# A new order of the work in each unit, float32r scores for layer 1's maxima, and head norms as a power on GpSimd

**Profiler page.** The page is one execution under the profiler, slowest core; times in us unless marked ns, Lnnn a source line. Parts: engine busy times, 40 slices in busy tenths (PEclk is TensorE's granted clock), DMA queues, the critical chain, the costliest instruction groups (busy, mean ns, idle before and its releaser), DMA issues.

```text
span 363.1 us, 6367 instructions
## 1 busy us (share of the span) xinstructions
PE 311.1 (86%) x2561; PEld 208.5 (57%) x2561; DVE 197.4 (54%) x524; ACT 137.4 (38%) x244; POOL 79.8 (22%) x129
## 2 busy tenths in 40 slices
PE   0769998888899888798898898889888887999996
PEld 0625444454455554445665565556466554999995
DVE  1333245268435834157356745864686754697763
ACT  1121214333344344133454554455544453524430
POOL 2211035015921731131033104203310201120000
PEclk9995579899999999699999999999999998999999
DMA  7950041000300000000000000000000000000000
GB/s 181 361 182 0 0 158 79 0 2 1 94 24 2 3 2 2 2 2 2 2 0 2 0 2 1 2 2 1 2 0 2 2 0 3 0 13 18 31 31 29
DMA packets 8190, 11.21 MB, mean 31 GB/s; under 512 B 1496, under 2 KB 7008, under 8 KB 8032
## 3 DMA queue, kind: packets, MB, share of 16 engines
q1 hardware_dynamic: 7456, 10.70, 9.1%
q10 hardware_dynamic: 704, 0.08, 0.2%
HBM read 9.72 MB, written 1.06 MB: 30 GB/s over the span
## 4 chain that ended last, share of the span: by engine, by line
PE 78%; DVE 9%; ACT 6%; issue 3%; DMA 2%; SPq 0%; DVEq 0%
PE ps L944 17%; PE ps L895 11%; PE ps L976 7%; PE ps L901 7%; PE ps L991 7%; PE ps L1087 7%; PE ps L1101 7%; PE ps L1019 4%; PE ps L967 3%; PE ps L935 3%; DVE stack L659 3%; DVE m L656 2%; DMA w_ada_sb<-in_w_adaT 2%; ACT raw L432 1%; PE ps L998 1%
## 5 line engine op out<-in xcount | busy, mean ns | idle before, releaser
L461 ACT ACTIVATE prob<-ps 128x768 f32<-128x768 f32 (+1 forms) x64 | 55.2, 914 | 69.4 <-PE ps L976 69.4
L944 PE MATMUL ps<-qk 32*128 32x256 f32 (+1 forms) x512 | 69.7, 392 | 1.5 <-DVE stack L659 1.5
L656 DVE TENSOR_REDUCE m<-ps 128x3 f32<-128x384 f32 x64 | 32.7, 553 | 64.3 <-PE ps L944 64.2
L659 DVE TENSOR_REDUCE stack<-ps 128x2 f32<-128x512 f32 x64 | 41.3, 687 | 36.7 <-PE ps L944 36.2
L944 PEld LDWEIGHTS ps<-qk 32*128 32x128 f32 x512 | 41.0, 195 | 22.5 <-issue 21.2
L901 PE MATMUL ps<-ident,stack 128*128 128x128 f32 x168 | 28.6, 289 | 24.6 <-ACT raw L432 5.8
L901 PEld LDWEIGHTS ps<-ident,stack 128*128 128x128 f32 x168 | 18.9, 145 | 38.6 <-issue 28.0
L976 PE MATMUL ps<-q,qk 32*128 32x256 f32 (+1 forms) x512 | 39.8, 387 | 0.5 <-ACT q L455 0.5
L294 POOL TENSOR_SCALAR var_eps<-mv 128x2 f32<-128x2 f32 x12 | 2.7, 229 | 145.8 <-DVE mv L598 145.8
L976 PEld LDWEIGHTS ps<-q,qk 32*128 32x128 f32 x512 | 28.6, 197 | 8.2 <-issue 6.0
L991 PE MATMUL ps<-prob,vaug 128*32 128x256 f32 (+1 forms) x512 | 31.4, 363 | 1.9 <-DVE o L677 1.9
(11 more groups left out here) (116 smaller groups left out, 506.4 us busy)
## 6 DMA issues: line engine op xcount, KB each, us to landing
w_ada_sb<-in_w_ada1T SPq DMA_DIRECT2D x1, 1536.0 KB, 9.7
w_ada_sb<-in_wfc1T SPq DMA_DIRECT2D x1, 1024.0 KB, 5.3
gamma<-gamma_dram SPq DMA_DIRECT2D x1, 1024.0 KB, 6.7
w_ada_sb<-in_wfc2T SPq DMA_DIRECT2D x1, 1024.0 KB, 5.3
out<-xs SPq DMA_DIRECT2D x4, 256.0 KB, 2.1
wqkv_sb<-in_wqkvT SPq DMA_DIRECT2D x2, 384.0 KB, 9.4
xs<-in_x SPq DMA_DIRECT2D x2, 256.0 KB, 4.5
w_ada_sb<-in_w_adaT SPq DMA_DIRECT2D x1, 512.0 KB, 5.8
```

The lines of the kernel that those rows point to most:

```text
L461: nc.scalar.activation(prob[:, g % 2, 2 * a:2 * a + 2, 0:cols], ps[:, TB + 2 * a:TB + 2 * a + 2, 0:cols], ACT.Exp, scale=scale).then_inc(e ...
L656: nc.vector.tensor_reduce(m3[:, j, :], ps[:, SB + use % 2, 0:3 * P].rearrange("p (s k) -> p s k", s=3), AX.X, ALU.max, negate=True).then_i ...
L659: nc.vector.tensor_reduce(stack[:, k % 2, :, GROUP * g + j, D], ps[:, SB + use % 2, :].rearrange("p (t k) -> p t k", t=NT), AX.X, ALU.max, ...
L944: last = mm(ps[:, bank, col:col + keys], qk[slot(j), 2 * g, t * P:(t + 1) * P], qk[slot(j), key_at(k, g), 0:keys], start=not opened, stop= ...
```

**Starting point.**

| | us |
|---|---|
| three runs | 361.34, 371.89, 368.16 (median 368.16) |
| the profiled execution, its span | 364.87, 363.1 |
| TensorE matmul busy | 311.1 (86%) |
| TensorE weight loads busy (overlap matmuls) | 208.5 (57%) |
| VectorE busy | 197.4 (54%) |
| ScalarE busy | 137.4 (38%) |
| GpSimd busy | 79.8 (22%) |

**Reference program.**

```python
# layer 0 (adaptive layer norm -> h)
q = rope(h @ Wq.T); c = h @ Wkd.T; k = rope(c @ Wku.T); v = c @ Wvu.T      # 4 key heads for 16 query heads
attn = softmax(where(sparse_mask, -inf, q @ k.T / 4))
x = x + (attn @ v) @ Wo.T
# layer 1 (adaptive layer norm -> xin)
q, k, v = split(xin @ Wqkv.T + concat(q_bias, 0, v_bias))
qn = q / maximum(norm(q), 1e-12) * sm                                      # per head, over 16 elements
kn = k / maximum(norm(k), 1e-12)
p = softmax(qn @ kn.T + attn_bias)                                         # attn_bias is all zeros here
x = x + ((p @ v) @ Wproj.T + bproj) * gamma1
h = gelu_tanh((ln(x) * (scale2 + 1) + shift2) @ Wfc1.T + bfc1)
x = x + (h @ Wfc2.T + bfc2) * gamma2
```

**Modification.** The work in a unit is put in another order on TensorE, ScalarE and VectorE (`xb_order` follows). Layer 1's `scores`, used for the maxima alone, read float32r copies of queries and keys (`qr`); `scores_T` still reads the float32 keys, so each fill in layer 1 is copied twice on ScalarE. The inverse square root of the head norms becomes three GpSimd instructions, one of them a power, and the Newton steps on VectorE go. The start of the MLP is interleaved differently with the end of the last unit. Some buffers share memory.

```diff
@@ layer 1's fills on ScalarE, and the scores on TensorE
 def take_late_fill(n, f):
     act.wait_ge(fill_written, fills_until(n, f))
     if layer(n) == 1:
-        dst = qk[:, 2 * f:2 * f + 2, :]
+        nc.scalar.activation(qr[:, 2 * f:2 * f + 2, :], ps[:, TB + f, :].rearrange("p (a t) -> p a t", a=2), ACT.Copy)
+        nc.scalar.activation(qk[:, f, :], ps[:, TB + f, T:2 * T], ACT.Copy).then_inc(fill_taken, 1)
     ...
 def scores(k, g, pair, masked):
     ...
-    last = mm(ps[:, bank, col:col + keys], qk[slot(j), 2 * g, t * P:(t + 1) * P],
-              qk[slot(j), key_at(k, g), 0:keys], start=not opened, stop=not opened or t == NT - 1)
+    queries, keys_of = (qk[:, g], qk[:, key_at(k, g)]) if L == 0 else (qr[:, 2 * g], qr[:, 2 * g + 1])
+    last = mm(ps[:, bank, col:col + keys], queries[slot(j), t * P:(t + 1) * P],
+              keys_of[slot(j), 0:keys], start=not opened, stop=not opened or t == NT - 1)
@@ GpSimd, after square_heads(n, 1)
+def head_norms(n):
+    pool.wait_ge(squares_summed, NT * (n - B + 1))
+    pool.tensor_scalar(nt_a[:], ss[:], 1e-24, None, ALU.max).then_inc(norms_floored, 1)
+    pool.wait_ge(norms_floored, n - B + 1)
+    pool.tensor_tensor(rs[:], nt_a[:], minus_half[:, 0:1].unsqueeze(2).to_broadcast([P, NT, 2 * H]),
+                       ALU.pow).then_inc(norms_rooted, 1)
+    ...
+    pool.tensor_tensor(rs[:, :, 0:H], rs[:, :, 0:H], sm[:].unsqueeze(1).to_broadcast([P, NT, H]),
+                       ALU.mult).then_inc(norms_ready, 1)
@@ VectorE
-def head_norms():        # 12 instructions: a floor, a first guess, 3 times 3 Newton steps, a product
-    ...
 def norm_stack(n, t):
+    dve.wait_ge(norms_ready, n - B + 1)
@@ VectorE, unit(k)
 maxima(k, 1, (0, 1))
 if p >= 0:
-    divide(p, 3)
+    divide(p, 2)
 ...
 maxima(k, 2, (0, 1))
+if p >= 0:
+    divide(p, 3)
 ...
 maxima(k, 2, (2, 3))
-divide(k, 0)
-if L == 1:
-    head_norms()
 maxima(k, 3, (0, 1))
 if L == 1:
     for t in range(NT):
         norm_stack(n, t)
+divide(k, 0)
 maxima(k, 3, (2, 3))
 if p >= 0:
     residual(p)
-divide(k, 1)
 if n < UNITS:
-    maxima(n, 0, range(GROUP))
-divide(k, 2)
+    maxima(n, 0, (0, 1))
+divide(k, 1)
+if n < UNITS:
+    maxima(n, 0, (2, 3))
@@ TensorE, unit(k)
 shifted_queries(k, 0)
 scores(k, 1, (0, 1), masked)
 scores_T(k, 0, masked)
 if p >= 0:
-    transposed_outputs(p, 3)
+    transposed_outputs(p, 2)
+if n < UNITS:
+    project_qkv(n, 1)
 scores(k, 1, (2, 3), masked)
 ...
-if n < UNITS:
-    project_qkv(n, 1)
+if p >= 0:
+    outputs(p, 3)

 shifted_queries(k, 1)
 scores(k, 2, (0, 1), masked)
 scores_T(k, 1, masked)
-outputs(k, 0)
+if p >= 0:
+    transposed_outputs(p, 3)
+if n < UNITS and layer(n) == 1:
+    project_qkv(n, 2)
+else:
+    transposed_norm(nn)
 scores(k, 2, (2, 3), masked)
 ...
+if n < UNITS and layer(n) == 1:
+    transposed_norm(nn)
+outputs(k, 0)
+
+shifted_queries(k, 2)
+scores(k, 3, (0, 1), masked)
+scores_T(k, 2, masked)
 if p >= 0:
     gathered_outputs(p)
 transposed_outputs(k, 0)
-if n < UNITS and layer(n) == 1:
-    project_qkv(n, 2)
-
-shifted_queries(k, 2)
-scores(k, 3, (0, 1), masked)
-scores_T(k, 2, masked)
-outputs(k, 1)
 scores(k, 3, (2, 3), masked)
-transposed_norm(nn)
+if n < UNITS:
+    first_fill(n)
 if p >= 0:
     project_outputs(p)
-transposed_outputs(k, 1)
-if n < UNITS:
-    first_fill(n)
+outputs(k, 1)

 shifted_queries(k, 3)
 if n < UNITS:
     scores(n, 0, (0, 1), masked)
 scores_T(k, 3, masked)
-outputs(k, 2)
+transposed_outputs(k, 1)
+if nn < UNITS:
+    project_qkv(nn, 0)
 if n < UNITS:
     scores(n, 0, (2, 3), masked)
-if nn < UNITS:
-    project_qkv(nn, 0)
-transposed_outputs(k, 2)
-
+outputs(k, 2)
 if n < UNITS:
     for f in range(1, LATE_FILLS[layer(n)] + 1):
         late_fill(n, f)
-outputs(k, 3)
```

More of the change, by code:

```diff
@@ L50, in xb_order @@
         order.append(("shifted", k, 1))
+        if n < UNITS and layer(n) == 1:
+            order.append(("qkv", n, 2))
+        order += [("norm", nn), ("shifted", k, 2)]
         if p >= 0:
             order.append(("gathered", p))
-        if n < UNITS and layer(n) == 1:
-            order.append(("qkv", n, 2))
-        order += [("shifted", k, 2), ("norm", nn)]
         if n < UNITS:
@@ L97, in key_at @@
 def key_at(k, g):
-    return 2 * g + 1 if layer(k) == 1 else 1 + 2 * (k % 2)
+    return g if layer(k) == 1 else NG + k % 2
 def build(nc, x, condT, w_adaT, w_ada1T, b_adaT, b_ada1, wqT, wkd, wkuvT, woT, wqkvT, q_bias, v_bias,
@@ L167, in build @@
         raw_b = sb("raw_b", [P, NT, QK0])
-        vraw = sb("vraw", [P, NT, C])
+        vraw = raw_b[:].rearrange("p t c -> p (t c)")[:, 0:NT * C].rearrange("p (t c) -> p t c", t=NT)
         ss = sb("ss", [P, NT, 2 * H])
         nt_a = sb("nt_a", [P, NT, 2 * H])
-        nt_b = sb("nt_b", [P, NT, 2 * H])
         rs = sb("rs", [P, NT, 2 * H])
         stack = sb("stack", [P, 2, NT, 2 * H, SLOT])
-        qk = sb("qk", [P, 2 * NG, T])
+        qk = sb("qk", [P, NG + 2, T])
+        qr = sb("qr", [P, 2 * NG, T], f32r)
         q2 = sb("q2", [P, 2, T])
@@ L186, in build @@
         o = sb("o", [P, NT, C])
-        oT = sb("oT", [P, NC, T])
-        scaled = sb("scaled", [P, NT, C])
+        late = w_ada_sb[:].rearrange("p k n -> p (k n)")
+        oT = late[:, 0:NC * T].rearrange("p (c t) -> p c t", c=NC)
+        scaled = late[:, NC * T:NC * T + NT * C].rearrange("p (t c) -> p t c", t=NT)
         w1_hi, w1_lo = sb("w1_hi", [P, NC, HID], f32r), sb("w1_lo", [P, NC, HID], f32r)
@@ L221, in build @@
                                                             sem("maxima_cleared"))
+        squares_summed, norms_floored, norms_rooted, norms_ready = (sem("squares_summed"), sem("norms_floored"),
+                                                                    sem("norms_rooted"), sem("norms_ready"))
         stack_ready, fill_written, fill_taken = sem("stack_ready"), sem("fill_written"), sem("fill_taken")
@@ L306, in make_v @@
                 else:
-                    pool.tensor_tensor(vaug[1][:, n % 2, :, :, 0:D], vraw[:].rearrange("p t (h d) -> p t h d", d=D),
+                    pool.tensor_tensor(vaug[1][:, n % 2, :, :, 0:D], vraw.rearrange("p t (h d) -> p t h d", d=D),
                                        qv_bias_sb[:, 1].rearrange("p (h d) -> p h d", d=D).unsqueeze(1)
@@ L316, in square_heads @@
                 pool.tensor_tensor(raw_a[:, t, :], raw[:, t, :], raw[:, t, :], ALU.mult).then_inc(squares_ready, 1)
+            def head_norms(n):
[4 more added lines that the diff above has]
+                                   ALU.pow).then_inc(norms_rooted, 1)
+                if n == B:
+                    pool.wait_ge(sm_ready, 1)
+                pool.wait_ge(norms_rooted, n - B + 1)
+                pool.tensor_tensor(rs[:, :, 0:H], rs[:, :, 0:H], sm[:].unsqueeze(1).to_broadcast([P, NT, H]),
+                                   ALU.mult).then_inc(norms_ready, 1)
             def add_bias(m):
@@ L391, in _ @@
                     square_heads(n, 1)
+                    head_norms(n)
                 add_bias(k + 2)
@@ L434, in take_qkv @@
                     act.wait_ge(v_ready, n)
-                    nc.scalar.activation(vraw[:].rearrange("p t c -> p (t c)"), ps[:, XB, :], ACT.Copy).then_inc(xb_taken, 1)
+                    nc.scalar.activation(vraw.rearrange("p t c -> p (t c)"), ps[:, XB, :], ACT.Copy).then_inc(xb_taken, 1)
             def take_first_fill(n):
                 act.wait_ge(xb_written, XI["fill", n] + 1)
-                keys = key_at(n, 0)
-                nc.scalar.activation(qk[:, 0:keys + 1:keys, :], ps[:, XB, :].rearrange("p (a t) -> p a t", a=2),
+                if layer(n) == 0:
+                    keys = key_at(n, 0)
+                    dst = qk[:, 0:keys + 1:keys, :]
+                else:
+                    nc.scalar.activation(qr[:, 0:2, :], ps[:, XB, :].rearrange("p (a t) -> p a t", a=2), ACT.Copy)
+                    dst = qk[:, 0:1, :]
+                tiles = 2 - layer(n)
+                nc.scalar.activation(dst, ps[:, XB, (2 - tiles) * T:2 * T].rearrange("p (a t) -> p a t", a=tiles),
                                      ACT.Copy).then_inc(xb_taken, 1)
@@ L445, in take_late_fill @@
                 if layer(n) == 1:
-                    dst = qk[:, 2 * f:2 * f + 2, :]
-                else:
[L448 to L451, removed]
+                    nc.scalar.activation(qr[:, 2 * f:2 * f + 2, :], ps[:, TB + f, :].rearrange("p (a t) -> p a t", a=2),
+                                         ACT.Copy)
+                    nc.scalar.activation(qk[:, f, :], ps[:, TB + f, T:2 * T], ACT.Copy).then_inc(fill_taken, 1)
+                else:
+                    tiles = 3 - f
+                    nc.scalar.activation(qk[:, 2 * f - 1:2 * f - 1 + tiles, :],
+                                         ps[:, TB + f, 0:tiles * T].rearrange("p (a t) -> p a t", a=tiles),
+                                         ACT.Copy).then_inc(fill_taken, 1)
             def take_shifted(k, g):
@@ L469, in take_gathered @@
```

(51 more changed lines are left out.)

**Outcome.** The kernel now needs 3.2% more time.

The changed kernel takes 377.47 us in the median of 10 runs (372.79 to 381.28), the kernel before 367.24 (361.34 to 373.08, 10 runs). The ratio is 1.0315, with a 95% interval of 1.024 to 1.0389: about 3% slower. The runs of one kernel spread over 2 to 5%, a slower group among them, and the medians are of all of them, while the ratios with an interval compare only the runs within about 1.5% of their kernel's fastest. The profiled execution took 378.87 us.

A forecast was written before the change was run, and what follows sets the result against it. The prediction took TensorE, busy or briefly waiting for copies out of bank XB, to bound the attention units. Scores 12 plus XB waits 14 less boundary 5 gave 21 us off 368.16: 347 us, between 334 and 359.

The forecast's parts named there:

- faster scores: Layer 1's scores on TensorE: float32r takes two heads from 1.13 to about 0.65 us, 32 pairs save about 15, 12 counted.
- the Newton steps are off the path: Head norms on VectorE: removing their Newton steps counts nothing by itself, since VectorE has slack.
- a slow power: Rival: GpSimd's power and double copies delay the first fill 3 us a unit, scores gain nothing: 370 us; within 2%: 0.09.
- hidden waits for XB: Attention units: other work between a write of bank XB and its next user hides most TensorE waits, 14 us won.
- a new wait at the unit's boundary: End of each unit: late fills, copied twice on ScalarE, delay the next transposed scores 1 to 1.5 us, 5 lost in all.
- a change pays as far as it shortens TensorE's own queue: Attention units: TensorE is the bound, VectorE and ScalarE have slack, so only time off TensorE's queue counts.

**Why the prediction was wrong.**

The change was forecast to win 21 us, and lost 10: 12 from faster scores and 9 from the order were forecast, and nothing for the norms; measured one on top of the other, the order won 7.6 us, the scores 6.1, and the norms on GpSimd cost some 24 to 27. The main cause is one instruction: the power over 64 columns takes 10.54 us on GpSimd, four times, and lies between the sums of squares and the stacks that the first fill transposes. TensorE waited 31.8 us for them in four pieces, of which some 8 are stacks slowed by the GpSimd work that the power had held up. With the power exchanged for a product of the same shape, on the same engine, the kernel took 343.35 us against 364.51 of the kernel before; with the power over half of the columns each wait was shorter by 5.1 us, the power by 5.11; with the norms back on VectorE and all else as changed the kernel took 350.84.

Two rows of the kernel before bear on the step that failed, a power of two columns and an addition of two columns on GpSimd (busy us, mean ns of one, idle before):

```profile
L297 POOL TENSOR_TENSOR rstd<-var_eps,minus_half 128x2 f32<-128x2 f32 x12 | 9.1, 759 | 1.0
L294 POOL TENSOR_SCALAR var_eps<-mv 128x2 f32<-128x2 f32 x12 | 2.7, 229 | 145.8 <-DVE mv L598 145.8
```

- **The step that failed** was the sentence that the Newton steps are off the path and count nothing. It priced what was taken away and put no price on what replaced it. The forecast named a slow power only as a rival, at 3 us a unit together with the double copies; it was 8 us of waiting a unit. The kernel before already had a power on GpSimd: 759 ns for two columns, where an addition of two columns took 229. An estimate from these is (759 - 229) / 2 = 265 ns a column, or 17 us for 64: too high (10.54 was measured) but enough to turn the forecast, which did not use these rows. The 12 VectorE steps that were replaced take 3.0 us in a row. The Trainium skill, "GPSIMD Engine Reference", section 4.1 (Engine selection), sends elementwise additions, products and maxima to VectorE, with GpSimd about twice as slow on two inputs; here the one GpSimd instruction, a power, took over three times as long as twelve on VectorE.
- **Off the path was true of the old order only.** With the order and the scores as changed and the norms back on VectorE, the 12 steps are on the chain; the kernel with the product, which leaves them out, is 350.84 - 343.35 = 7.5 us faster. By the traces 4.7 us of that are low clock: the projections, which come right behind short waits for VectorE, took 20.3 us in all and 15.6 with the product. The new order took most of VectorE's slack and the faster scores little of it: the score matmuls wait 1.5 us for VectorE in the kernel before, 3.5 in the new order with float32 scores, and 3.9 with float32r.
- **The low clock behind a wait was left out.** In a wait of 8.5 us without a matmul the granted clock went from 1.00 (2.4 GHz) to 0.50 (1.2 GHz); it still read 0.50 when the matmuls came back and 1.00 only some us later, and a projection took 3.13 us instead of 1.97. The Trainium skill, "TensorE: Matmul & The Clock Gate", Part 1, says that an idle array falls to half its clock and that activity releases it; the trace agrees. With the product, TensorE was busy for 289.3 us, with the power for 300.0, for the same matmuls. Of these 10.7 us the projections and fills behind the waits make up 7.1; the rest is spread, 1.2 of it over projections of layer 0 that run before the first power, so it is not all the power's.
- **The order came near its size, in part by luck.** Forecast: 14 us from hidden waits for XB, less 5 for a new wait at the unit's boundary, 9 in all. Alone, the new order took 356.92 us against 364.51, 7.6 us less (by the ratio, 0.9705 with 0.9588 to 0.9822, it is nearer 11). The gain is as forecast: over the whole trace TensorE's waits for ScalarE, most of them for XB, fell from 23.4 to 9.0 us. The loss lay elsewhere. The boundary cost 2.9 us and not 5 (5.5 with the float32r scores, 1.25 a unit in layer 1), and TensorE's waits for VectorE, which the forecast only touched on, rose from 12.0 to 20.1.
- **The float32r scores were right in rate and half right in time.** Two heads take 0.50 us instead of 1.13, better than the forecast 0.65. Of 20.1 us of TensorE work saved, the time shows 6.1, where 12 was forecast: that a change pays as far as it shortens TensorE's own queue did not hold. In the traces without the power, from one unit's bias for the values to the next, layer 1 takes 30.1, 31.2 and 31.1 us with float32r and 32.1, 32.0 and 33.6 with float32. So 2.1, 0.8 and 2.5 us show, where 5.0 us of work went. The first pair of a group saves 0.3 us and not 0.63, because the transposed scores behind it then wait for ScalarE's copy of the queries; the boundary wait doubles from 0.62 to 1.25 us; and in the middle one of the three units the projection ran at the low clock with float32r (3.58 us) and not with float32 (1.97). The rest stays open.

**What to carry to other kernels.**

Price the new instruction before the old ones are struck from the sum: look for the same operation on the same engine anywhere in the trace, and scale it by its columns. Work that moves to a slower engine adds its latency to whatever waits for it, and the order hides only so much; here about 2.5 of 10.5 us. A wait of some microseconds on TensorE is charged twice, once as idle time and once as low clock behind it; with the norms back on VectorE, short waits of under 1 us close together were so too, in some units and not in others.

**What the runs showed of the hardware.**

GpSimd's power costs by the column: 770 ns for 2, 5.43 us for 32 and 10.54 us for 64 columns of 128 partitions, about 158 ns a column, where a product over 64 columns took 293 ns in all.

VectorE and GpSimd can hold each other up when both work on two inputs in SBUF. The stack product on VectorE took 1.74 us while GpSimd added a bias to x and one to the values beside it, and 0.68 us otherwise. GpSimd's addition for the values took 1.71 us instead of 1.27 then; its addition to x, which came first, took 1.30 us as always. In the kernel before, a Newton step is held up (timeline, start us, busy us):

```profile
200.41 1.27 POOL L307 TENSOR_TENSOR vaug<-vraw,qv_bias_sb 128x512 f32<-128x512 f32 x1 [5.36 <-ACT vraw L435]
200.44 1.32 DVE L641 TENSOR_TENSOR nt_b<-nt_a,ss 128x64 f32<-128x64 f32 x1
```

That step takes 0.23 us elsewhere; here it lasts as long as GpSimd's addition, which is not slowed. The Trainium skill, "GPSIMD Engine Reference", section 1 (Specifications), says that the two engines share their interfaces to SBUF and contend when a VectorE instruction has two SBUF inputs, which agrees. The maxima, which read PSUM, took 1.29 us for two while GpSimd's power ran and the same without it.
